# First layer: TensorE's second fill of a chunk moved ahead of the state term

## The chip, the cores and the metric

The kernel runs on one core of a Trainium2 chip. The number that counts is the device time of one execution in microseconds (us). The kernel before takes 4570.49 us, the median of three runs (4569.2 to 4575.73 us).

## The reference

The program is two layers over a tensor x of 8 images, 512 channels, 32 x 32 places. Only the first layer is touched. It normalises x by groups, takes every place as a token (1024 tokens an image), and runs a state-space block over the tokens of each image in order:

```python
xn = (t - mu) * lax.rsqrt(var + EPS) * ln_w + ln_b
zxbcdt = jnp.einsum('blc,dc->bld', xn, in_proj_w)        # z (1024), xBC (1152), dt (16)
conv = lax.conv_general_dilated(xBC ...)                  # 4 taps, per channel
xBC = jax.nn.silu(conv + conv1d_b)                        # xh (1024), Bm (64), Cm (64)
dt = jax.nn.softplus(dt + dt_bias);  A = -jnp.exp(A_log)
def step(h, inp):                                         # scan over the tokens
    dA = jnp.exp(dtt * A)
    h = h * dA[..., None, None] + jnp.einsum('bh,bhp,bs->bhps', dtt, xt, Bt)
    y = jnp.einsum('bhps,bs->bhp', h, Ct)
y = ys + D[None, None, :, None] * xh
y = y * jax.nn.silu(z);  y = y * lax.rsqrt(jnp.mean(y * y, -1, keepdims=True) + EPS) * rms_w
out = einsum(y, out_proj_w), then a 1x1 convolution, batch norm, relu, and x is added
```

The second layer (linear attention, then a mixture of 32 experts) is the same in both kernels.

## The kernel before, in words

The 8192 tokens go by in 16 sets of 512 tokens (`t` in the code), two sets an image; `p`, 0 or 1, is the half of the image. Each set has two jobs. The A job is the input side: load and normalise the tokens, transpose them, project them with the input weights, convolve. The B job is the scan, done in four chunks of 128 tokens, `c` = 0 to 3. A product inside the chunk stands for what its own tokens add to each other (`a0` to `a3` and `d0` to `d3`), and the state `st` carries what earlier chunks add. The A job of set t+1 and the z projections of set t are spread as *fills* between the steps of the B job of set t.

For each engine a list of names gives the order of its steps in a chunk, and a table says which units of the A job stand at each fill `F1`, `F2`, ... of each chunk. Nothing else sets the order: an engine walks its list and stands still where a step waits for a semaphore, with all that follows queued behind it. TensorE's list is `PE_ORDER` (line 299), its table `PE_FILL`. The names that matter here:

- `e0`, `e1`: spread decays into two PSUM banks (L653); `xa`, `xb`: transpose x (L658); `gb`: B and C of the chunk (L662, L663)
- `a0` to `a3`: the exponents inside the chunk, four banks (L668); ScalarE makes `es` of them (L795, L797), and VectorE multiplies by `gm` (L969)
- `dx`: D times x into the accumulator `psY` (named `yacc` in the profile), 8 products (L672); it waits for VectorE's `yg` of the chunk before
- `yo`: the state term, 8 products `bd` times `ce` added into `psY` (L677). It waits for VectorE's `ce` (L957) and ScalarE's `bd` (L808)
- `d0` to `d3`: the products inside the chunk, added into `psY` (L639), each of which waits for VectorE's `m0` to `m3` (L969)
- `Oss`, `Oout`: the norm's sum (L695) and output product (L700) of the chunk before; `st`: the new state (L685)
- units of the fills: `z0` to `z7`, `x0` to `x8` and `dt` are projections of 12 matmuls each (L590 to L592); `n0` to `n3` transpose the next tokens (L603) and wait for VectorE's `gn` (L845); `b0` to `b3` transpose the normalised tokens back (L609); `t3` transposes the running sums (L623)

The fill `F2` on TensorE holds `z2 n0 n1` in chunk 0, `b0 b1 b2 b3` in chunk 1, `x3` in chunk 2 and `t3 x8` in chunk 3. In the last set the A job is absent, so only `z2` is left.

Six PSUM banks are given out in turn, in the order of the units in `PE_ORDER`. `dx`, `yo` and `d0` to `d3` take none of them. A unit may write its bank once the unit that had it last has been read: `b0` follows `xa` of chunk 1, `b1` follows `xb`, `b2` follows `e1`, `b3` follows `gb`. After `b0` comes ScalarE's scaling into `xnf` and its copy `xnh` (L735, L737), then VectorE's difference `xnl` (L862), and only then may ScalarE scale `b1`, and so on to `b3`. ScalarE takes this run of four after `a1`, VectorE after `m0` and `m1`, and both take it ahead of the work on `a2`. `dt` and `x0` in chunk 1's `F4` need the last `xnl`.

Of the kernel before, what the change touches and what calls it, by code (L numbers as in the profile page):

```python
# [62 lines left out]
def first_layer(nc, io, consts, keep, debug=None):  # L63

    ctx = ExitStack()
    with ctx:
        def sb(name, shape, dt=F32):
            return ctx.enter_context(nc.sbuf_tensor(name, shape, dt))

        def sem(name):  # L70
            return ctx.enter_context(nc.semaphore(name))
# [214 lines left out]
        st = sb("st", [P, NZ, HD])  # L286
# [9 lines left out]
        DTV, WEND = range(2)  # L296
        dts = tha

        PE_ORDER = "e0 xa xb e1 gb a0 F1 a1 dx yo F2 d0 a2 Oss Oout d1 a3 F3 d2 st F4 d3 F5".split()
        PE_FILL = {(0, "F1"): "z0 z1", (0, "F2"): "z2 n0 n1", (0, "F3"): "z3 n2 n3 z4", (0, "F4"): "z5 z6", (0, "F5"): "z7",  # L300
                   (1, "F2"): "b0 b1 b2 b3", (1, "F4"): "dt x0", (1, "F5"): "dT x1",
                   (2, "F1"): "x2", (2, "F2"): "x3", (2, "F3"): "cs x4", (2, "F4"): "x5", (2, "F5"): "x6",
# [16 lines left out]
        def fill(table, c, s):  # L319
            return table.get((c, s), "").split()  # L320

        units = []
        for c in range(CH):
            for s in PE_ORDER:
                if s[0] == "F":
# [31 lines left out]
        flat = lambda order, table: [u for c in range(CH) for s in order for u in fill(table, c, s) if u[0] != "z"]  # L357
        peA = Count(sem("pe_a"), flat(PE_ORDER, PE_FILL))
        peZ = Count(sem("pe_z"), [f"z{d}" for d in range(NZ)])
        peB = Count(sem("pe_b"), per_chunk(*[s for s in PE_ORDER if s[0] not in "FO"]))  # L360
        peO = Count(sem("pe_o"), per_chunk("ss", "out"))
# [35 lines left out]
        def walk(engine, order, table, stage_a, stage_z, stage_b, stage_o, before=None):  # L397

            if before:
                before()  # L400
            for n in flat(order, table):
                stage_a(0, 0, n, PRO)

            def slot(t, p, mode):
                for c in range(CH):
                    for s in order:
                        if s[0] == "F":
                            for u in fill(table, c, s):
                                if u[0] == "z":
                                    stage_z(t, p, int(u[1:]), mode)  # L410
                                elif mode != LAST:
                                    stage_a(t + 1, 1 - p, u, mode)
                        elif s[0] != "O":
                            stage_b(t, p, s, c, mode)
                        elif c:
                            stage_o(t, p, s, c - 1, mode)
                        elif mode != FIRST:
                            stage_o(t - 1, 1 - p, s, CH - 1, mode)
            slot(0, 0, FIRST)
            for b in range(NB - 1):  # L420
                slot(b * 2 + 1, 1, STEADY)
                slot(b * 2 + 2, 0, STEADY)
            slot(NBLK - 1, 1, LAST)
            for s in order:
                if s[0] == "O":
                    stage_o(NBLK - 1, 1, s, CH - 1, END)
# [10 lines left out]
        with nc.Block() as block:  # L437
# [112 lines left out]
            def _(pe):  # L550
# [151 lines left out]

                walk(pe, PE_ORDER, PE_FILL, stage_a, stage_z, stage_b, stage_o)

# [295 lines left out]
def attention(nc, io, consts):  # L1000
# [3 lines left out]
    with ctx:  # L1004
# [3 lines left out]
        def sem(name):  # L1008
# [57 lines left out]

        PE_ORDER = """o0 x6- r5- o1 T0_0+ T1_0+ T2_0+ T3_0+ x7- r6- K0_0+ w4 K1_0+ w5 V0_0+ o2 w6 V1_0+ w7 r7- Q0_0+ Q1_0+ o3 Q2_0+ x0 Q3_0+ o4
                      T0_1+ T1_1+ T2_1+ T3_1+ x1 r0 K0_1+ o5 K1_1+ x2 r1 V0_1+ V1_1+ Q0_1+ o6 D+ Q1_1+ x3 r2 Q2_1+ z0+ o7 Q3_1+ x4 r3
# [9 lines left out]
        def periods(order):  # L1078

            for x in order:  # L1080
                if x[-1] == "+":
                    yield 0, x[:-1]
            for t in range(NB):
                for x in order:
                    if x[-1] == "+":
                        if t + 1 < NB:
                            yield t + 1, x[:-1]
                    elif x[-1] == "-":
                        if t:
                            yield t - 1, x[:-1]  # L1090
                    else:
                        yield t, x
            for x in order:
                if x[-1] == "-":
                    yield NB - 1, x[:-1]
# [9 lines left out]
        RING = 4  # L1105
        ring_at = {u: i for i, u in enumerate(u for u in periods(PE_ORDER) if u[1][0] in "TKVQDzw")}
        ring_units = list(ring_at)
# [866 lines left out]
def program(nc, io):  # L1974
    ctx = ExitStack()
    with ctx:
        def sb(name, shape, dt=F32):
            return ctx.enter_context(nc.sbuf_tensor(name, shape, dt))
        consts = {k: sb("k_" + k, [P, P]) for k in _CONSTS1}
        first_layer(nc, io, consts, None)  # L1980
        consts["probs"] = sb("probs", [P, NT // 4])
        attention(nc, io, consts)
        keep = {"wur": sb("wur", [P, 2, FF]), "wuh": sb("wuh", [P, KC, FF], F32R), "wul": sb("wul", [P, KC, FF], F32R), "wdr": sb("wdr", [P, 4, 2, C]), "slot": sb("slot", [P, 2]),
                "rowi": sb("rowi", [P, 2 * E], I32), "blkf": sb("blkf", [P, E, 2])}
        keep["wu_in"] = [ctx.enter_context(nc.semaphore(f"wu_in{i}")) for i in range(2)]
        keep["wd_in"] = [ctx.enter_context(nc.semaphore(f"wd_in{i}")) for i in range(4)]
        routing(nc, io, consts, keep)
        experts(nc, io, consts, keep)
# [63 lines left out]
```

How the kernel before makes its waits and increments, by code:

```python
    def wait(self, engine, t, name, back=0):  # L54
        engine.wait_ge(self.sem, (t + (2 - back)) * self.n + self.at[name] + 1)
# [82 lines left out]
                @block.sync  # L138
                def _(sp):
                    with sp.Fori(0, NB // 2) as h:
                        for q in range(2):
                            sp.wait_ge(gx_used, 2 * h + q + 1)
                            sp.dma_start(gx[:, q], io["x_ch"][bass.ds(2 * h + q, 1)].rearrange("b (k p) n -> p (b k) n", p=P)).then_inc(gx_ins[q], 16)
                    sp.wait_ge(win_hi, 2)
                    sp.dma_start(wsplit[:, :, 0].rearrange("t p n -> p t n"), winh[:, :, :].bitcast(F32)).then_inc(ws_out, 16)
                    sp.wait_ge(win_lo, 1)
                    sp.dma_start(wsplit[:, :, 1].rearrange("t p n -> p t n"), win[:, :, :]).then_inc(ws_out, 16)
                    sp.wait_ge(ws_out, 32)
# [1 line left out]
                @block.gpsimd  # L150
                def _(pool):
                    for dst, src in loads:
                        pool.dma_start(dst, src).then_inc(w_in, 16)
                    nc.gpsimd.memset(nhalf[:, :], -0.5).then_inc(p_s, 1)
                    pool.wait_ge(p_s, 1)
                    nc.gpsimd.memset(csN[32:64, :, :], 1.0).then_inc(p_m, 1)
                    pool.wait_ge(p_m, 1)
                    nc.gpsimd.memset(bd[:, :, :], 0.0).then_inc(p_m, 1)
                    pool.wait_ge(p_m, 2)
                    pool.wait_ge(w_in, 16 * len(loads))
                    pool.wait_ge(p_s, 1)
```

## Time and profile before

| | |
|---|---|
| median of three runs | 4570.49 us |
| the profiled execution's own time | 4570.91 us |
| its span, first to last instruction | 4569.1 us |
| TensorE busy | 4018.8 us (88%) |
| VectorE busy | 2775.0 us (61%) |
| ScalarE busy | 1690.2 us (37%) |
| GpSimd busy | 818.3 us (18%) |
| mean granted TensorE clock | 0.941 |

PE is TensorE's matmuls, PEld its weight loads, DVE VectorE, ACT ScalarE, POOL GpSimd. A busy share near 90% means that TensorE is the engine to look at, but matmuls overlap in the trace and their ends are modelled, so the shares do not say how much a gap is worth. The granted clock is a share of TensorE's full 2.4 GHz; 0.5 is its other level, 1.2 GHz. The span has three parts: setup up to about 184 us, the 16 sets of the first layer up to about 2356 us, and the second layer.

### The profile page before, as it was taken

To read this page: it belongs to the slowest core of one execution; us is meant where nothing else is said; L and a number is where in the kernel's file an instruction comes from. 1 tells how busy PE (TensorE), PEld (TensorE's weight loads), DVE (VectorE), ACT (ScalarE), POOL (GpSimd) and SP (SyncE) were. 2 spreads that over 40 slices of the span, in tenths; PEclk is the share of its full clock that TensorE was granted. 3 is DMA by queue.
4 is the path that set the end of the run, shared out by engine and by line. 5 is a ranking of instruction groups with operands and counts; after the bars stand their busy time and mean duration, and the time that the engine had idled before them with its cause. 6 is when DMAs were issued, how large, how long until landed. Compare 5 with 4: busy or idle time off the path is not lost. (4 is left out here: it accounts for less than half of the span.)

```text
span 4569.1 us, 55301 instructions
## 1 busy us (share of the span) xinstructions
PE 4018.8 (88%) x19160; PEld 2834.8 (62%) x19160; DVE 2775.0 (61%) x5240; ACT 1690.2 (37%) x2714; POOL 818.3 (18%) x985
## 2 busy tenths in 40 slices
PE   2699999999999999999958999999912999999998
PEld 1466666666666666666635666666511777777776
DVE  5576666776666776666735666666664544555553
ACT  1344444444444444444422222222201444444442
POOL 3111122111121111212110000000011122212221
PEclk9799999999999999999979999999955999999999
DMA  8322222322322322322220111111112455555553
GB/s 315 101 96 87 98 99 89 104 92 84 102 93 85 109 87 89 102 89 94 79 95 7 57 58 58 57 57 57 67 44 61 147 148 135 163 154 153 144 139 83
DMA packets 162511, 454.56 MB, mean 99 GB/s; under 512 B 21784, under 2 KB 24168, under 8 KB 161856
## 3 DMA queue, kind: packets, MB, share of 16 engines
q1 hardware_dynamic: 143824, 402.47, 26.0%
q0 software_dynamic: 18416, 48.55, 5.2%
q8 instruction: 161, 2.64, 0.2%
q14 instruction: 110, 0.90, 0.1%
HBM read 372.00 MB, written 79.44 MB: 99 GB/s over the span
## 5 line engine op out<-in xcount | busy, mean ns | idle before, releaser
L590 PE MATMUL ring<-xnh,wt 128*128 128x512 f32 x1152 | 489.6, 425 | 9.3 <-ACT xnh L737 6.5
L591 PE MATMUL ring<-xnl,wt 128*128 128x512 f32 x1152 | 463.8, 403 | 0.0
L592 PE MATMUL ring<-xnh,wt 128*128 128x512 f32 x1152 | 463.5, 402 | 0.0
L700 PE MATMUL ring<-wcf,yb 128*128 128x512 f32 x1024 | 458.0, 600 | 0.0
L929 DVE SCALAR_TENSOR_TENSOR cv<-raw,cw,cv 128x512 f32<-128x512 f32 x432 | 354.9, 822 | 93.1 <-ACT cv L773 77.6
L969 DVE TENSOR_TENSOR es<-es,gm 128x512 f32<-128x512 f32 x256 | 206.5, 812 | 326.4 <-ACT es L797 326.3
L1847 ACT CAST wdh<-wdr 128x1024 fp32r<-128x1024 f32 x176 | 184.2, 1048 | 471.1 <-PE psD L1832 289.3
L700 PEld LDWEIGHTS ring<-wcf,yb 128*128 128x128 f32 x1024 | 190.8, 191 | 215.9 <-issue 215.9
L1917 DVE TENSOR_TENSOR wdl<-wdr,wdh 128x1024 fp32r<-128x1024 f32 x176 | 215.2, 1224 | 178.2 <-ACT wdh L1847 178.2
L1945 DVE TENSOR_TENSOR al<-av,ah 128x512 fp32r<-128x512 f32 (+1 forms) x176 | 121.8, 692 | 326.1 <-ACT ah L1864 326.1
L590 PEld LDWEIGHTS ring<-xnh,wt 128*128 128x128 f32 x1152 | 224.7, 195 | 113.8 <-issue 50.5
L1817 PE MATMUL psU<-xgh,wuh 128*128 128x512 f32 (+1 forms) x704 | 281.0, 399 | 11.1 <-DVE xgl L1926 11.1
L1830 PE MATMUL psD<-wdh,ah 128*128 128x512 f32 x704 | 282.7, 402 | 0.0
L1818 PE MATMUL psU<-xgl,wuh 128*128 128x512 f32 (+1 forms) x704 | 278.7, 396 | 0.0
L1832 PE MATMUL psD<-wdh,al 128*128 128x512 f32 x704 | 278.7, 396 | 0.0
L1819 PE MATMUL psU<-xgh,wul 128*128 128x512 f32 (+1 forms) x704 | 278.2, 395 | 0.0
L1831 PE MATMUL psD<-wdl,ah 128*128 128x512 f32 x704 | 278.0, 395 | 0.0
L592 PEld LDWEIGHTS ring<-xnh,wt 128*128 128x128 f32 x1152 | 224.1, 195 | 52.5
L591 PEld LDWEIGHTS ring<-xnl,wt 128*128 128x128 f32 x1152 | 224.9, 195 | 41.9
L1230 PE MATMUL qR<-hTh,wh 128*128 128x512 f32 x512 | 225.5, 440 | 28.5 <-DVE hTl L1366 28.5
L1262 PE MATMUL qO<-wop,q 128*128 128x512 f32 x512 | 240.2, 613 | 1.2 <-DVE q L1417 1.2
L1318 ACT ACTIVATE er<-qR 128x512 f32<-128x512 f32 x96 | 57.4, 598 | 489.6 <-PE qR L1232 489.6
(309 smaller groups left out, 8102.6 us busy)
## 6 DMA issues: line engine op xcount, KB each, us to landing
wt<-win_split SPq DMA_DIRECT2D x288, 512.0 KB, 3.3
wdr<-in_w_down SPq DMA_DIRECT2D x176, 512.0 KB, 3.9
wur<-in_w_up SPq DMA_DIRECT2D x32, 682.5 KB, 5.3
rows<-xrow SPq DMA_DIRECT2D x64, 272.0 KB, 2.1
gx<-in_x_ch SPq DMA_DIRECT2D x8, 2048.0 KB, 14.3
xc<-in_x_ch SPq DMA_DIRECT2D x16, 1024.0 KB, 5.2
xres<-in_x_tok SPq DMA_DIRECT2D x64, 256.0 KB, 3.7
tokens<-xres SPq DMA_DIRECT2D x64, 256.0 KB, 2.0
```

The source lines that it names most:

```text
L590: nc.tensor.matmul(out[:, :], wt[:, s, 0, q], xnh[:, i, :], start=(i == 0), stop=False)
L591: nc.tensor.matmul(out[:, :], wt[:, s, 0, q], xnl[:, i, :], start=False, stop=False)
L592: mm = nc.tensor.matmul(out[:, :], wt[:, s, 1, q], xnh[:, i, :], start=False, stop=(i == KC - 1))
L700: mm = nc.tensor.matmul(out[:, :], yb[:, d, :], wcf[:, d, :], start=(d == 0), stop=(d == NZ - 1))
L929: dveA.inc(nc.vector.scalar_tensor_tensor(cv[:, d % 3], raw[:, d % 2, j:j + BLK], cw[:, d, j:j + 1], cv[:, d % 3], ALU.mult, ALU.add), f"c ...
L1262: mm = nc.tensor.matmul(psO[c % 2][:, :], q[:, p, k, c * P:(c + 1) * P], wop[:, p, k, :], start=(k == 0), stop=(k == KC - 1))
L1817: nc.tensor.matmul(bank[0:m, :], wuh[:, k, fs], xh[:, k, :], start=(k == 0), stop=False)
L1818: nc.tensor.matmul(bank[0:m, :], wuh[:, k, fs], xl[:, k, :], start=False, stop=False)
L1819: mm = nc.tensor.matmul(bank[0:m, :], wul[:, k, fs], xh[:, k, :], start=False, stop=(k == KC - 1))
L1830: nc.tensor.matmul(psD[b][:, :], ah[:, f, ts], wdh[:, r, e, :], start=(f == 0), stop=False)
L1831: nc.tensor.matmul(psD[b][:, :], ah[:, f, ts], wdl[:, r, e, :], start=False, stop=False)
L1832: mm = nc.tensor.matmul(psD[b][:, :], al[:, f, ts], wdh[:, r, e, :], start=False, stop=(f == FT - 1))
```

## The change

In `PE_ORDER` of the first layer `F2` and `yo` change places.

```diff
-        PE_ORDER = "e0 xa xb e1 gb a0 F1 a1 dx yo F2 d0 a2 Oss Oout d1 a3 F3 d2 st F4 d3 F5".split()
+        PE_ORDER = "e0 xa xb e1 gb a0 F1 a1 dx F2 yo d0 a2 Oss Oout d1 a3 F3 d2 st F4 d3 F5".split()
```

No instruction is added or removed. Only TensorE's order differs; those of VectorE, ScalarE, GpSimd and SyncE are word for word the same. `yo` takes no bank, so every unit keeps the bank that it had.

TensorE in chunk 1 of a set before, from `gb` to the output product (`x` and a number: that many in a row):

```order
 L662 MATMUL ring<-cm,bm 128x128
 L663 MATMUL ring<-k_ident,bm 128x64
 L668 MATMUL ring<-rhsA,csN 128x512 x2
 L672 MATMUL yacc<-xs,ddiag 128x128 x8
 L677 MATMUL yacc<-ce,bd 128x128 x8
 L609 MATMUL ring<-k_ident,tn 128x128 x16
 L639 MATMUL yacc<-es,xdt 64x128 x4
```

and the same place now:

```order
 L662 MATMUL ring<-cm,bm 128x128
 L663 MATMUL ring<-k_ident,bm 128x64
 L668 MATMUL ring<-rhsA,csN 128x512 x2
 L672 MATMUL yacc<-xs,ddiag 128x128 x8
 L609 MATMUL ring<-k_ident,tn 128x128 x16
 L677 MATMUL yacc<-ce,bd 128x128 x8
 L639 MATMUL yacc<-es,xdt 64x128 x4
```

The 16 transposes of `b0` to `b3` now stand between `dx` and the state term.

TensorE in chunk 0 of a set, the piece of the difference that ends the state term's move (the lines with - are the last of `z2`, and `n0` and `n1`, where they stood):

```order
-L591 MATMUL ring<-xnl,wt 128x512
-L592 MATMUL ring<-xnh,wt 128x512
-L590 MATMUL ring<-xnh,wt 128x512
-L591 MATMUL ring<-xnl,wt 128x512
-L592 MATMUL ring<-xnh,wt 128x512
-L603 MATMUL ring<-k_ident,xc 128x128 x8
 L639 MATMUL yacc<-es,xdt 64x128 x4
 L668 MATMUL ring<-rhsA,csN 128x512
```

Here the projection `z2` and the transposes `n0` and `n1` now come before the state term, so `n0` comes earlier by one state term and the state term later by a whole fill.

## Rows read from the trace of the kernel before

**Rows 1.** The page: the span and the busy time by engine.

```profile
span 4569.1 us, 55301 instructions
PE 4018.8 (88%) x19160; PEld 2834.8 (62%) x19160; DVE 2775.0 (61%) x5240; ACT 1690.2 (37%) x2714; POOL 818.3 (18%) x985
```

**Rows 2.** Grouped lines of TensorE, 184 to 2356 us: instructions | busy us, mean ns | idle before.

```profile
L677 PE MATMUL yacc<-ce,bd 128*128 128x128 f32 x1024 | 136.5, 290 | 40.9 <-DVE ce L957 39.4 <-ACT bd L808 0.8
L609 PE MATMUL ring<-k_ident,tn 128*128 128x128 f32 x240 | 31.1, 286 | 0.0
```

**Rows 3.** Timeline, TensorE, chunk 1 of a set: start us, us, engine, line, instructions [idle before].

```profile
1190.68 2.05 PE L672 MATMUL yacc<-xs,ddiag 128*128 128x128 f32 x16 [0.33 <-DVE yb L983]
1194.96 2.05 PE L677 MATMUL yacc<-ce,bd 128*128 128x128 f32 x16 [2.23 <-DVE ce L957]
1196.85 1.91 PE L609 MATMUL ring<-k_ident,tn 128*128 128x128 f32 x16
1198.69 0.66 PE L639 MATMUL yacc<-es,xdt 128*64 128x128 f32 x8
...
1207.79 0.66 PE L639 MATMUL yacc<-es,xdt 128*64 128x128 f32 x8
```

**Rows 4.** Timeline, VectorE, the same chunk.

```profile
1192.33 0.68 DVE L952 TENSOR_TENSOR xw<-ring,smb 128x512 f32<-128x512 f32 x1
...
1193.26 1.64 DVE L957 TENSOR_TENSOR ce<-ce,cm 128x1024 f32<-128x1024 f32 x1
1194.83 2.07 DVE L969 TENSOR_TENSOR es<-es,gm 128x512 f32<-128x512 f32 x2
1198.94 0.69 DVE L862 TENSOR_TENSOR xnl<-xnf,xnh 128x512 fp32r<-128x512 f32 x1 [2.04 <-ACT xnh L737]
...
1206.85 0.69 DVE L969 TENSOR_TENSOR es<-es,gm 128x512 f32<-128x512 f32 x1 [0.46 <-ACT es L797]
```

**Rows 5.** Timeline, ScalarE, the same chunk.

```profile
1194.18 0.63 ACT L797 ACTIVATE es<-es 128x512 f32<-128x512 f32 x1
1197.48 0.78 ACT L735 ACTIVATE xnf<-ring,lnb,lnw 128x512 f32<-128x512 f32 x1 [2.67 <-PE ring L609]
```

**Rows 6.** Timeline, GpSimd, the same chunk.

```profile
1196.31 1.49 POOL L531 TENSOR_TENSOR st<-st,etot 128x512 f32<-128x512 f32 x1
```

**Rows 7.** Windows from the state term on, three sets; the third last number is the granted clock.

```profile
244.70:249.70 5.00, 5.00 (x30) 5.00 (x31) 1.92 (x2) 1.20 (x2) 2.75 (x3) 0.66 0.00 0
516.20:521.20 5.00, 4.97 (x44) 4.41 (x45) 2.67 (x3) 1.59 (x3) 2.80 (x3) 1.00 0.00 0
...
2282.30:2287.30 5.00, 4.99 (x28) 3.93 (x29) 1.95 (x2) 0.60 (x1) 2.77 (x3) 0.66 0.00 0
```

**Rows 8.** Windows of 8 us after the wait at a set's start, three sets.

```profile
468.50:476.50 8.00, 7.97 (x40) 6.20 (x41) 8.00 (x12) 5.32 (x9) 5.09 (x5) 1.00 0.71 241
602.90:610.90 8.00, 8.00 (x28) 6.01 (x28) 8.00 (x12) 3.90 (x6) 4.59 (x4) 0.79 0.72 226
1006.70:1014.70 8.00, 7.97 (x22) 6.04 (x23) 8.00 (x12) 3.89 (x6) 4.68 (x5) 0.57 0.51 171
```

**Rows 9.** Timeline, VectorE: chunk 3's `ce`, and the first convolution of a set.

```profile
1123.22 1.21 DVE L957 TENSOR_TENSOR ce<-ce,cm 128x1024 f32<-128x1024 f32 x1
...
1216.39 2.32 DVE L929 SCALAR_TENSOR_TENSOR cv<-raw,cw,cv 128x512 f32<-128x512 f32 x3 [4.50 <-ACT cv L773]
```

**Rows 10.** Timeline, TensorE: chunk 3's state term; transposes and wait at a set's start.

```profile
1124.48 2.05 PE L677 MATMUL yacc<-ce,bd 128*128 128x128 f32 x16 [0.28 <-DVE ce L957]
...
1276.70 1.13 PE L658 MATMUL ring<-k_ident,xs 128*128 128x128 f32 x8
...
1279.93 0.79 PE L662 MATMUL ring<-cm,bm 64*128 64x128 f32 x2 [1.77 <-DVE st L974]
```

**Rows 11.** Timeline, chunk 0 of a set: VectorE's `gn`, TensorE's `n0` and `n1`.

```profile
1013.82 2.78 DVE L845 TENSOR_SCALAR xc<-xc,gnab 128x512 f32<-128x512 f32 x4
...
1023.00 1.03 PE L603 MATMUL ring<-k_ident,xc 128*128 128x128 f32 x8
```

## The prediction

> **What bounds the kernel now.** I read the page first: TensorE is busy for 88% of the span, no other engine for more than 61% [rows 1]. Then TensorE's idle time, line by line, in the first layer. The longest is before the state term `yo` (L677): 40.9 us, of which 39.4 us end with VectorE's `ce` [rows 2]. Then the timeline, to see where these lie. In each of the 16 sets, chunk 1 has a wait of 2.23 us before `yo` [rows 3]; 16 x 2.23 = 35.7 us, the bulk of the 40.9. Chunk 0 has none, because its `F1` gives TensorE 24 matmuls while VectorE works. In chunk 1 `F1` is empty, so TensorE arrives at `yo` early. Chunk 3 has waits of about 0.28 us in some sets [rows 10]; the rest lies in the last set.
>
> Two more views matter. The windows give the granted clock: right after that wait it averages 0.66 over 5 us in 7 of the 16 sets and 1.00 in the other nine [rows 7], where the first and the last of the seven stand and one of the nine. 0.66 is a mixture of the two levels, 1.2 and 2.4 GHz: 0.34 x 5 us = 1.70 us of work lost each time. Before each of these falls TensorE had stood for 2.23 us. The second is who sets the time in the rest of a set. In chunk 1 VectorE waits 4.50 us for the first convolution's input, which comes from TensorE's `x0` by way of ScalarE [rows 9]. From there VectorE works almost without a gap to the set's end, where TensorE waits 1.77 us for VectorE's state sum [rows 10]. So the loop that sets the time is: TensorE from the set's start through chunk 1 to `x0`, then VectorE from `x0` to the end of the set. A gain on TensorE counts if it lies before `x0`; later it only makes the waits at the end longer.
>
> **The change part by part.** It costs no instruction. In every chunk one fill goes ahead of `yo`, and `d0` follows `yo`.
>
> Chunk 1, 15 sets. The last set has no A job; the trace counts 240 = 15 x 16 back transposes (L609) [rows 2], so only 15 have `b0` to `b3` to put there. Before, with the full clock: `dx` runs from 1190.68 to 1192.73 by its modelled end (it passes the last of its products on some 0.15 us sooner, as `yo` does: 2.05 us long, 1.89 us to the next start); then the wait of 2.23 us; `yo` from 1194.96 to 1196.85; the transposes from 1196.85 to 1198.69, which is 1.84 us; `d0` at 1198.69 [rows 3]. Now the transposes start at about 1192.6. Can they? `b0`'s bank was freed by the reading of `xa`, which VectorE ends before it begins its last `xw` at 1192.33. `b1`'s is freed when that `xw` ends, at 1193.01 at the latest, and `b1` comes a quarter of 1.84 us after `b0`, at about 1193.1. `b3`'s is free before `ce` begins at 1193.26, and `b3` comes at about 1194.0 [rows 4]. `b2`'s was read by ScalarE before `a1`. So they run through and end at about 1194.5; `ce` still lets `yo` go at 1194.96, since nothing on VectorE moves ahead of it. A wait of about 0.4 us is left. `d0` then follows at 1196.85 in place of 1198.69: 1.84 us gained. `m0`, which `d0` needs, is the first of a pair that starts at 1194.83 and takes 2.07 us together [rows 4], so it is there. What is covered is the transposes, not the wait: 15 x 1.84 = 27.6 us.
>
> What is late next? ScalarE is free at 1194.81 and now waited for `b0` until 1197.48 [rows 5]. It will start `xnf` at about 1194.8. VectorE's first `xnl` then waits for its own pair `m0`, `m1`, which ends at 1196.90 with its tail, against 1198.94 before: 2.0 us earlier [rows 4]. The run of four is tied up between the two engines and shifts as a whole, so `m2`, at 1206.85, comes 2.0 us earlier too, and TensorE's `d2`, at 1207.79 [rows 3], can come 1.84 us earlier. Two things could spoil that. GpSimd's decay of the state now runs beside the first `xnl` (1196.31 for 1.49 us) [rows 6]. The nearest rows for what that costs VectorE are `ce`, 1.64 us beside GpSimd in this chunk [rows 4] against 1.21 us in chunk 3 [rows 9], and I take 0.3 us here, which the slack between `m2`'s end (1207.54) and `d2` (1207.79), 0.25 us, plus the 0.16 us gained, about covers. At worst it costs 0.43 x 15 = 6.5 us; a gain there is excluded, since the work is the same. With the whole 1.84 us kept, `x0` and all after it shift by it.
>
> The clock, chunk 1. Six of the seven slow stretches lie in the 15 sets. With a stand of 0.4 us in place of 2.23 us I expect none of them: the 0.28 us in chunk 3 [rows 10] is followed by none, nor is the 0.33 us before `dx` [rows 3] by itself. 6 x 1.70 = 10.2 us. The bounds: none saved, or all; a loss is the fourth rival.
>
> On this the Trainium skill says something that speaks against the change ("TensorE: Matmul & The Clock Gate", Part 4, PE-mode transpose): in transpose mode the clock gate does not count the array as busy in the same way. The trace bears this out in part: at a set's start 8 transposes stand ahead of the wait of 1.77 us [rows 10], and there slow stretches follow in 14 of 15 sets, more often than after the longer wait of chunk 1. By this rule `F2`'s transposes would be no cover for the clock and the sum would be 27.6 us alone; that is a rival below.
>
> The clock, set starts. The wait of 1.77 us is not touched, and neither is its cause. What follows it in 8 us is a clock of 1.00 once, 0.79 in 10 sets and 0.57 in four ([rows 8] has one of each): 0, 1.7 or 3.4 us lost, 10 x 1.7 + 4 x 3.4 = 30.6 us in all. Which of the three a set gets shifts with its time; I take no change. The bounds are all of them gone, -30.6 us, and all at the 3.4, +20.4 us; both ends would need 15 sets to fall alike, and I allow 12 us to either side.
>
> Chunk 0. `n0` now comes one `yo` earlier, at about 1021.1 in place of 1023.00, and needs `gn`, which VectorE ends at 1016.60 [rows 11]. 4.5 us of cover: no wait. If it were gone, each set would lose up to 1.84 us. `yo` ends where `F2` ended before, and `d0` is unmoved. Nobody else waits for `yo` until the next chunk's `E0` and `bd` on ScalarE, more than 20 us on.
>
> Chunks 2 and 3. The projections `x3`, `t3` and `x8` come 1.84 us earlier, but ScalarE is then still busy with work that waits for VectorE. The 0.28 us before chunk 3's `yo` vanish and come back at the set's end, since VectorE sets the time there. Nothing, 0 to -2 us.
>
> The sum: the profiled execution's 4570.91 - 27.6 - 10.2 = 4533.1 us. It lies 0.4 us above the median of the runs, so 4532.7 against the median; I say 4532.
>
> **The rivals.**
> - The clock falls as before. For it: the set starts, where transposes and a wait together are followed by slow stretches nearly always [rows 8, 10]. Against it: in the 15 sets the transposes are TensorE work at the full rate of issue. Only the 27.6 us are gained: 4570.5 - 27.6 = 4543.
> - VectorE gives nothing back. If the set were VectorE's from start to end, TensorE's gain would return as a longer wait at the next set's start, 1.77 + 1.84 us. For it: VectorE is almost gapless in chunks 2 and 3. Against: its 4.50 us before the first convolution [rows 9]. No change: about 4570.
> - A fill blocks what it was put in front of. `n0` waits for `gn`, or `b1` and `b3` for their banks, and `yo` is queued behind. Priced at one `yo` in chunk 0 of 15 sets it takes the gain back, 27.6 of 37.8 us: about 4560. Against it stand the 4.5 us [rows 11].
> - Slower: the clock gets worse in chunk 1. If 1.84 us of transposes with the rest of the wait count as standing still in every set, not in six of 15, and the fall lasts as long as the worst at a set's start (3.4 us lost, [rows 8]), it costs 15 x 3.4 - 10.2 = 40.8 us against 27.6 gained: 4570.5 + 13.2 = 4584. It decides from 12 of the 15 sets on (12 x 3.4 = 40.8 lost, 37.8 to be had). For it, the one set start in each pair that falls so deep; against, that the deep fall never followed the 2.23 us of chunk 1.
>
> **How the numbers follow.** My forecast 0.70, the clock as before 0.13, VectorE 0.07, a blocking fill 0.05, slower 0.05. The range: from the forecast 12 us down for set starts that go well and some more, 4517; upward over the clock rival with the 6.5 us of the late `m2`, 4549. That leaves out under 2 in 10. A measurement of this kernel can tell about 0.2%, 9 us, from no change. Faster by more: forecast, clock, and half of the blocking fill, with a little taken off, 0.86. Within: 0.09. Slower: 0.05.
>
> **What would show it.** In the changed kernel's timeline of chunk 1: the back transposes right behind `dx`, then `yo` after some 0.4 us in place of 2.23, and `d0` 1.9 us after `yo` starts. The idle time before L677 falls from 40.9 to 8 to 12 us (15 x 0.4, the last set's 2.23 and the rest). The granted clock after chunk 1's `yo` is 1.00 in all of the 15 sets, and the wait of 1.77 us at set starts has the same length. It is wrong if that wait has grown, if L609, L603 or L639 show new idle time, or if slow stretches follow the transposes.

## The result

The changed kernel takes 4539.50 us, the median of six runs (4532.32 to 4544.52), against 4570.91 us, the median of six runs of the kernel before (4564.0 to 4575.73). The ratio is 0.9935, with a 95% interval of 0.9925 to 0.9946: 31 us faster, 25 to 34 by the interval. The forecast was 4532, range 4517 to 4549. In a later session the same kernel gave 4539.3 us. Two executions of the kernel before in the session of experiments 1 to 4 took 12807 and 18198 us; the ratios leave them out.

The profiled execution spans 4536.2 us, 32.9 us less than before. The page looks the same at first sight:

```profile
span 4536.2 us, 55301 instructions
PE 4007.8 (88%) x19160; PEld 2827.2 (62%) x19160; DVE 2786.4 (61%) x5240; ACT 1687.8 (37%) x2714; POOL 820.9 (18%) x985
```

Every share is what it was [rows 1]. The grouped lines of TensorE in the first layer show the change (`L662` stands behind the wait at a set's start, `L639` are `d0` to `d3`):

```profile
L677 PE MATMUL yacc<-ce,bd 128*128 128x128 f32 x1024 | 127.6, 278 | 9.7 <-DVE ce L957 8.9 <-ACT bd L808 0.8
L609 PE MATMUL ring<-k_ident,tn 128*128 128x128 f32 x240 | 30.5, 276 | 0.0
L662 PE MATMUL ring<-cm,bm 64*128 64x128 f32 x128 | 30.2, 318 | 25.9 <-DVE st L974 25.9
L639 PE MATMUL yacc<-es,xdt 128*64 128x128 f32 x2048 | 168.8, 286 | 19.3 <-DVE es L969 19.3
```

and before, for the last two:

```profile
L662 PE MATMUL ring<-cm,bm 64*128 64x128 f32 x128 | 30.4, 319 | 26.5 <-DVE st L974 26.5
L639 PE MATMUL yacc<-es,xdt 128*64 128x128 f32 x2048 | 168.8, 286 | 11.5 <-DVE es L969 11.4
```

The idle time before the state term fell from 40.9 to 9.7 us [rows 2]. The wait at the sets' starts (L662) did not take its place: it is 1.77 us as before, and 1.10 us in the last set. But the idle time before `d0` to `d3` (L639) grew by 7.8 us. Some 3.2 us of it stand before chunk 1's `d2`, the rest before chunk 3's `d3`, which waits 1.19 us in place of 0.63 us in every second set.

Chunk 1 of a set on TensorE, from the timeline (start, length, engine, line, instructions, idle time before):

```profile
1173.67 2.05 PE L672 MATMUL yacc<-xs,ddiag 128*128 128x128 f32 x16 [0.32 <-DVE yb L983]
1175.56 2.03 PE L609 MATMUL ring<-k_ident,tn 128*128 128x128 f32 x16
1177.97 2.05 PE L677 MATMUL yacc<-ce,bd 128*128 128x128 f32 x16 [0.38 <-DVE ce L957]
1179.95 0.66 PE L639 MATMUL yacc<-es,xdt 128*64 128x128 f32 x8
...
1189.31 0.66 PE L639 MATMUL yacc<-es,xdt 128*64 128x128 f32 x8 [0.19 <-DVE es L969]
```

The transposes run in what was the wait. `yo` starts 4.30 us after `dx` (before: 4.28 [rows 3]); `d0` follows it 1.98 us later, where it took 3.73 us. One thing is new: TensorE waits 0.19 to 0.20 us for `m2` before `d2` in 14 of the 15 sets, and 0.47 us in one.

The same chunk on VectorE, and GpSimd's decay:

```profile
1177.84 2.08 DVE L969 TENSOR_TENSOR es<-es,gm 128x512 f32<-128x512 f32 x2
1179.84 1.53 DVE L862 TENSOR_TENSOR xnl<-xnf,xnh 128x512 fp32r<-128x512 f32 x1
1182.92 0.69 DVE L862 TENSOR_TENSOR xnl<-xnf,xnh 128x512 fp32r<-128x512 f32 x1 [1.55 <-ACT xnh L737]
...
1188.57 0.69 DVE L969 TENSOR_TENSOR es<-es,gm 128x512 f32<-128x512 f32 x1 [0.47 <-ACT es L797]
```

```profile
1179.33 1.48 POOL L531 TENSOR_TENSOR st<-st,etot 128x512 f32<-128x512 f32 x1
```

The first `xnl` takes 1.53 us, its three sisters 0.69 us each. That is the time in which GpSimd's decay runs.

The granted clock after chunk 1's `yo`, in the first set, in one in the middle and in the last set, which has no transposes (the columns as in [rows 7]):

```profile
244.10:249.10 5.00, 4.96 (x32) 3.48 (x33) 3.44 (x4) 2.57 (x4) 2.81 (x3) 1.00 0.00 0
1178.00:1183.00 5.00, 5.00 (x32) 3.52 (x33) 3.45 (x4) 2.50 (x4) 2.73 (x3) 1.00 0.00 0
2244.70:2249.70 5.00, 4.96 (x28) 4.20 (x29) 1.98 (x2) 0.37 (x1) 2.80 (x3) 0.66 0.00 0
```

The 15 sets with transposes have no slow stretch there; six of them had one before. The last set still waits 2.23 us and still has one.

**Where the 32.9 us are.** I measured every set of both traces in three pieces; a slow stretch is one in which the granted clock is at its lower level. All figures are differences of starts in the timelines.

| piece | before | after | over the layer |
|---|---|---|---|
| chunk 1's `dx` to the convolution of `x0`, full clock | 25.71 us | 24.24 us | 15 x 1.47 = 22.0 us gained |
| the same where a slow stretch follows `yo` | 27.35 us, in 6 of 15 sets | none | 6 x 1.64 = 9.8 us gained |
| set start (L662) to chunk 1's `dx`, above its 43.36 us without a slow stretch, in the 15 sets after the first | 26.7 us | 19.6 us | 7.1 us gained |
| the convolution of `x0` to the next set's start | 65.22 and 63.31 us by turns | 65.25 and 63.53 us | 15 pieces, 1.8 us lost |

These give 37.1 us. The last norm product of the first layer starts at 2308.24 us in place of 2345.72 us: 37.5 us. The rest of the program, in which nothing was changed, took 2228.0 us in this trace and 2223.4 us in that of before: 4.6 us lost again. The granted clock over that part averages 0.91 in place of 0.92.

### The profile page after: what moved, and what is told of

Same layout as the page of the kernel before. It is cut to its first block and busy times, and to the rows that moved or that the text cites. A ratio compares the mean times of both kernels' runs of the same rounds, so it can differ in the third digit from the quotient of the medians.

```text
span 4536.2 us, 55301 instructions
## 1 busy us (share of the span) xinstructions
PE 4007.8 (88%) x19160; PEld 2827.2 (62%) x19160; DVE 2786.4 (61%) x5240; ACT 1687.8 (37%) x2714; POOL 820.9 (18%) x985
```

## The experiments

Every kernel here was run five times beside the kernel before, those of experiments 2 and 3 eleven times. In the profiles of variants the line numbers are a few higher; the tile names are the same.

**1 and 2. Which chunk holds the gain.** TensorE's order per chunk:

```diff
+                    seq = list(order)
+                    if order is PE_ORDER and c not in (1,):        # second kernel: (0, 2, 3)
+                        i = seq.index("F2")
+                        seq[i:i + 2] = ["yo", "F2"]
-                    for s in order:
+                    for s in seq:
```

Chunk 1 alone:

> The swap of F2 and yo in chunk 1 alone; chunks 0, 2 and 3 keep yo ahead of F2, no work is left out. Theory: all of the gain lies in chunk 1, through the transposes that leave TensorE's path (1.47 us by 15 sets = 22 us in the trace after) and through the slow stretches that no longer follow the wait (6 x 1.64 = 10 us). So this kernel takes the whole gain: 31 us below the kernel before, 4540 +- 5. Rival: the fills moved in chunks 0, 2 and 3 carry a part of it; then it gains clearly less than 31 us.

Measured: 4534.2 us against 4572.1 us, ratio 0.9918 (0.9905 to 0.9932), 38 us faster.

The other three chunks alone:

> The swap in chunks 0, 2 and 3 alone, chunk 1 as before; no work left out. Theory: no gain, 4571 +- 5, with the wait of 2.23 us before chunk 1's yo still in all 16 sets and some 6 or 7 slow stretches after it. Rival (the other chunks carry a part): the missing part of 31 us shows here.

Measured: 4579.6 us against 4572.1 us, ratio 1.0020 (1.0010 to 1.0029), 7.5 us slower by the medians. The wait of 2.23 us was there, and eight slow stretches after it. So chunk 1 holds the whole gain, and the other three together cost time. I had not expected that for either kernel.

**3. Filling the wait without moving work.** The order of before, and ahead of chunk 1's `yo`:

```diff
                     if s == "yo":
+                        if c == 1 and mode != LAST:
+                            for k in range(KC):
+                                free(("A", f"b{k}"), t, mode)
+                                for q in range(CH):
+                                    nc.tensor.transpose(bank("A", f"b{k}")[:, q * P:(q + 1) * P], tn[:, q, k * P:(k + 1) * P], ident[:, :])
                         dveB.wait(pe, t, f"ce_{c}")
```

> The order of before, but in chunk 1 TensorE does the 16 transposes of b0 to b3 once more, ahead of yo, into the same banks, where the real ones overwrite them. So the wait of 2.23 us is filled with TensorE work of 1.9 us, and no work leaves the path. Theory (two parts, clock and moved work): only the clock's part is gained, 6 x 1.64 = 10 us, so about 4561, with no slow stretch after chunk 1's yo in the 15 sets. Rival A: the filled wait does not matter to the clock (slow stretches go by something else, or transposes do not count as work): no gain, 4571, slow stretches in 5 to 7 of 15 sets. Rival B: the clock is worth more than it seems by the rows (more than 15 us).

Measured: 4564.3 us against 4572.1 us, ratio 0.9981 (0.9972 to 0.9990): 4.6 to 13 us faster, 7.8 us by the medians. The timeline of TensorE shows the transposes twice, with the wait filled:

```profile
1052.65 2.03 PE L678 MATMUL ring<-k_ident,tn 128*128 128x128 f32 x16
1055.06 2.05 PE L682 MATMUL yacc<-ce,bd 128*128 128x128 f32 x16 [0.37 <-DVE ce L962]
1056.95 1.91 PE L609 MATMUL ring<-k_ident,tn 128*128 128x128 f32 x16
```

From `dx` to the convolution of `x0` it is 25.72 us in all sets (once 25.84), the full-clock value of before, and no slow stretch follows `yo` in the 15 sets. TensorE does 240 transposes more and the kernel is faster. Rival A falls, and so does B. Over all twelve traces of this case it is the same: in the ten in which transposes fill this wait, none of the 15 sets has a slow stretch there; in the two with the wait, 6 and 7 of the 15 have one. The first two terms of the sum, moved work and clock, are separate, and the clock's is what its rows say.

**4. Why `m2` is late.** The changed kernel with, on GpSimd in chunk 1, the decay behind the reciprocal root:

```diff
+        POOL_ORDER_1 = "s0 Ot F1 Or dec F2".split()
...
-                    for s in order:
+                    for s in (POOL_ORDER_1 if order is POOL_ORDER and c == 1 else order):
```

> The changed kernel, and GpSimd's decay of the state (dec) in chunk 1 moved from right behind the sums of squares to behind its reciprocal root; no work left out. Theory: the first xnl of chunk 1 takes 1.53 us because GpSimd's decay runs beside it; freed of it, it takes 0.69 us, m2 is 0.8 us earlier, the wait of 0.19 us before d2 goes, and the convolution of x0 comes 0.19 to 0.35 us earlier in each of 15 sets: 3 to 5 us below the changed kernel, 4535 +- 5; the trace decides more sharply than the time. Rival: the length of xnl has another cause (its own wait for ScalarE's copy): it stays 1.53 us and nothing is gained.

Measured: 4541.0 us against 4572.1 us, ratio 0.9936 (0.9923 to 0.9950), no better than the changed kernel's 4539.5 us. VectorE's rows:

```profile
1042.58 2.08 DVE L970 TENSOR_TENSOR es<-es,gm 128x512 f32<-128x512 f32 x2
1044.58 0.68 DVE L863 TENSOR_TENSOR xnl<-xnf,xnh 128x512 fp32r<-128x512 f32 x1
```

The first `xnl` takes 0.68 us, the wait before `d2` is gone, and `dx` to the convolution takes 23.98 us, 0.26 us less in each set, as expected. That the decay beside it lengthens the first `xnl`, and with it makes `m2` late, is shown. The time did not follow: 4541.0 us lies outside the 4535 +- 5 us that I had expected, and a gain of 3.9 us by rows was not to be seen in the medians. In this trace every second set's start has a slow stretch of the deep kind, 0.57 over 8 us; by the starts the sets lose 20.7 us there, against 19.6 us in the changed kernel. That covers about 1 us; the rest stays open, and the runs of one kernel lie up to 12 us apart.

**5 and 6. Do the other chunks really cost?** The changed kernel and chunk 1 alone once more, in one session.

> The changed kernel itself once more, beside the kernel with the swap in chunk 1 alone, to see whether the other chunks cost anything. By the runs so far: the swap in the other chunks alone came out 8.5 us slower than before, the swap in chunk 1 alone 38 us faster, the whole change 31 us faster. Theory: the other chunks cost something, 1.2 to 1.7 us by VectorE's rows (0.2 us in every second set) and some us by deeper slow stretches at set starts; the changed kernel is 3 to 8 us slower than chunk 1 alone in the same session. Rival: they cost nothing that lasts, and the 8.5 us and the 7 us between sessions are chance; the two agree within 3 us.

Measured: 4539.3 us, ratio 0.9932 (0.9918 to 0.9945).

> The swap in chunk 1 alone once more, the partner of the run above: 3 to 8 us below the changed kernel by the theory, within 3 us of it by the rival.

Measured: 4535.5 us, ratio 0.9922 (0.9908 to 0.9935). The difference of 3.8 us agrees in sign and size with the 5.3 us between the sessions, but the intervals overlap.

**7 and 8. Which of them.** The list of chunks in the edit of experiment 1 becomes `(0, 1, 2)`, then `(1, 3)`.

> The swap in chunks 0, 1 and 2, chunk 3 as before; no work left out. Theory: it is chunk 3 that costs: d3 comes sooner there, its multiplication on VectorE (m3) runs beside GpSimd's reciprocal root, which takes 0.93 us in place of 0.55 us and holds up the output sum, 0.2 us in every second set, and with it the slow stretches at set starts fall deeper. So this kernel behaves as chunk 1 alone: from the convolution of x0 to the next set's start 63.3 us, and 4535 +- 3. Rival: the cost lies in chunks 0 or 2, and this kernel takes 63.5 us there and 4539.

Measured: 4534.7 us, ratio 0.9921 (0.9907 to 0.9935).

> The swap in chunks 1 and 3 alone; no work left out. Theory: the cost of the other chunks is all here: 63.5 us from the convolution to the next set's start in every second set, and 4539 +- 3. Rival: 63.3 us and 4535.

Measured: 4539.5 us, ratio 0.9929 (0.9916 to 0.9943). In the three series with chunk 3 swapped (the changed kernel twice, and this one) the median lies at 4539.3 to 4539.5 us; in the three series in which chunk 1 is swapped and chunk 3 is not, at 4534.2 to 4535.5 us. From the convolution to the next set's start it takes 63.5 us in every second set with chunk 3 swapped, 63.3 us without. GpSimd and VectorE at the end of chunk 3 in the changed kernel:

```profile
1256.30 0.93 POOL L545 TENSOR_TENSOR rr<-rr,nhalf 128x1 f32<-128x1 f32 x1 [12.65 <-DVE rr L987]
```

```profile
1256.14 0.68 DVE L969 TENSOR_TENSOR es<-es,gm 128x512 f32<-128x512 f32 x1
1257.33 0.76 DVE L992 SCALAR_TENSOR_TENSOR ring<-ring,rr,bias_bc 128x512 f32<-128x512 f32 x1 [0.51 <-POOL rr L545]
```

And GpSimd with chunk 1 alone swapped:

```profile
1259.25 0.55 POOL L549 TENSOR_TENSOR rr<-rr,nhalf 128x1 f32<-128x1 f32 x1 [12.65 <-DVE rr L991]
```

```profile
1259.52 0.69 DVE L973 TENSOR_TENSOR es<-es,gm 128x512 f32<-128x512 f32 x1 [0.34 <-ACT es L801]
1260.12 0.75 DVE L996 SCALAR_TENSOR_TENSOR ring<-ring,rr,bias_bc 128x512 f32<-128x512 f32 x1
```

The reciprocal root takes 0.93 us in place of 0.55 us when `m3` comes early enough to run beside it, and VectorE's output sum waits for it. That explains 0.22 us x 7 = 1.5 us. The other 3 us of the 4.5 are not explained. The six traces do not put them in the first layer: its last norm product starts at 2308.2, 2311.2 and 2314.5 us with chunk 3 swapped, at 2309.1, 2310.2 and 2311.9 us without, 1.0 us apart in the mean. What follows, where the kernels do not differ, took 2228.0, 2229.0 and 2222.3 us against 2225.0, 2220.0 and 2220.0 us, 4.8 us apart. Three traces of a kind are few, and why the second layer should differ is not shown.

**9 and 10. The wait that is left.** The changed kernel, with chunk 0's `z0` issued ahead of `gb`, in its old bank:

```diff
+                        if order is PE_ORDER and c == 0 and s == "gb":
+                            stage_z(t, p, 0, mode)
                         if s[0] == "F":
                             for u in fill(table, c, s):
+                                if order is PE_ORDER and u == "z0":
+                                    continue
```

> The changed kernel, with chunk 0's first z projection (z0, 12 matmuls) taken out of F1 and issued ahead of gb, into the bank that it had; no work left out. It fills the wait of 1.77 us for VectorE's state sum at each set's start. Theory: that wait lies on the path (TensorE from the set's start to x0), so 15 x 1.77 = 26.6 us come off, and the slow stretches after it (26 us of work lost in the changed kernel's trace) shrink, most of them gone: 4490, and 4513 if they stay. Rival: GpSimd and ScalarE, which get a0 and gb 1 us later, hold up yo or Oss in chunk 0, and the wait comes back there: 4535.

Measured: 4501.2 us against 4572.5 us, ratio 0.9841 (0.9828 to 0.9854): 71 us faster than before, 38 us faster than the change. TensorE at a set's start:

```profile
1246.05 0.50 PE L594 MATMUL ring<-xnh,wt 128*128 128x512 f32 x1
...
1248.99 0.49 PE L666 MATMUL ring<-cm,bm 64*128 64x128 f32 x2
...
1250.35 0.50 PE L594 MATMUL ring<-xnh,wt 128*128 128x512 f32 x1 [0.60 <-DVE xw L956]
```

The wait of 1.77 us before L662 is gone; 0.60 us come back before `z1`, whose bank VectorE has not yet read. It falls between my two numbers, 4490 and 4513, and not because half of the stretches stayed. The length of a set without a slow stretch went from 132.85 to 131.95 us: 0.9 us, or some 14 us over 15 sets, where I had counted 26.6. The rest of the gain is the clock: eleven slow stretches at set starts became four.

The three together: `z0` ahead, chunk 1 alone swapped, the decay later.

> z0 ahead of gb, the swap of F2 and yo in chunk 1 alone, and GpSimd's decay of chunk 1 behind its reciprocal root; no work left out. By the rows: the kernel above, less 0.26 us in each of 15 sets (3.9 us) for the decay, less 1 to 2 us for the other chunks: 4485 if the slow stretches at set starts go, 4508 if they stay. Rival: with z0 gone from F1, chunk 0's yo, which here stands ahead of F2, waits for VectorE's ce, and a part is lost again (up to 1 us in a set).

Measured: 4494.1 us against 4572.5 us, ratio 0.9827 (0.9813 to 0.9840), the fastest: 78 us below the kernel before. The clock at a set's start:

```profile
1240.00:1248.00 8.00, 7.42 (x34) 5.30 (x34) 7.94 (x13) 4.82 (x8) 2.41 (x2) 1.00 0.72 260
```

Between 221 us, early in the first set, and 2217 us no slow stretch is left. I had given 4485 us for this case, with the whole 1.77 us of each set taken off; the 0.57 us or so that TensorE still waits before `z1` in each of 15 sets, 8.6 us, stood in no term. That is about the miss of 9 us, but no run shows it apart from the rest.

## Why the prediction was right, and where it missed

- **What bounds.** Right, in the form of two halves of a set. In the set of [rows 3] and in the same set after, VectorE's timeline from the convolution of `x0` on was the same to 0.02 us for 58 us; only its start had moved. "Almost without a gap" was too strong, since VectorE is idle for 7 to 8 us of the 63 to 65, but the gaps are within 0.2 us the same in both traces. A gain ahead of `x0` comes through in full.
- **The transposes, 27.6 us.** The mechanism was right, the term was too large: 22.0 us, 1.47 us a set in place of 1.84. The step that failed is "what is late next": I allowed GpSimd's decay 0.3 us on the first `xnl` and held that the slack covers it. It cost 0.84 us, and 0.19 us of it reached TensorE before `d2`. Without it the gain would be 1.73 us a set (experiment 4); the rest, about 0.1 us, is `d0`, 1.98 us behind `yo` in place of 1.89. My worst case, a loss of 0.43 us a set, held: 0.37 us were lost.
- **The clock in chunk 1, 10.2 us.** Right: none of the six stretches is left, 9.8 us by the rows, and experiment 3 shows the term alone. The rival that transposes are no cover for the clock is dead; it would have needed slow stretches among the 15 sets. The Trainium skill ("TensorE: Matmul & The Clock Gate", Part 4, PE-mode transpose) says that transposes do not count as busy in the same way for the clock. Here the measurement differs, and it decides: with 16 transposes and a stand of 0.37 us where 2.23 us were idle, the clock stayed at 1.00 in all 15 sets. Whether products would hold it better was not run. The slower rival's argument had a misreading in it: the deep falls were at four of the 15 set starts, not at one of each pair.
- **The set starts, no change, 12 us to either side.** The bounds held. 7.1 us were gained in this trace, 2.5 us in its repeat. No step of mine foresaw a gain here; it is luck.
- **Chunks 2 and 3, 0 to -2 us.** Wrong in sign. I looked only at whether TensorE's earlier work would be used and said that the 0.28 us would come back as a wait. I did not ask what an earlier `d3` and `m3` would run into: the medians are about 4.5 us higher with chunk 3 swapped, of which 1.5 us are explained by rows. The sign of being wrong that I had named for L639 came up here and before chunk 1's `d2`.
- **The second layer.** It stood in no term. Over twelve traces the time behind the first layer's last norm product ranged from 2219.5 to 2229.0 us with the same instructions; between these two it was 4.6 us against the change.
- **The sum.** It had 37.8 us; the trace has 32.9. From the one to the other: 5.6 us less for the transposes, 0.4 less for the clock in chunk 1, 7.1 more for the set starts, 1.8 less behind `x0`, 4.6 less in the second layer, and 0.4 more for what the table leaves out, most of it the setup. So two things that I had not forecast, the set starts and the second layer, cancelled in part. With neither, the trace would have gained 30.4 us; with the second layer's loss alone, 25.8 us, about 4545 us, still in the range but nearer to the clock rival's 4543 than to 4532. The medians differ by 31 us.
- **The slower rival and the blocking fill.** No new idle time before L609 or L603, and `n0` never waited: the 4.5 us of cover held.

## What to carry to other kernels

Work that is ready belongs in front of a step that waits, if the queue is in order: it comes off the path at its own length, not at the wait's. A wait on TensorE costs a second time when the clock falls behind it, and here even useless work in it paid. But move only the place that waits (here chunk 1): the same swap where nothing waited brought nothing, and made VectorE and GpSimd meet.

## What the runs showed of the hardware

- **VectorE beside GpSimd.** A subtraction of two SBUF tiles of 128x512 took 0.69 us alone and 1.53 us beside GpSimd's product of the same size. GpSimd's product took 1.48 us there and 1.03 us where experiment 4 put it, with VectorE idle. GpSimd's power on one column took 0.55 us alone and 0.93 us beside VectorE's product. The Trainium skill ("GPSIMD Engine Reference", Specifications) says that GpSimd shares its SBUF interfaces with VectorE and that they contend where the VectorE instruction has two SBUF inputs; both cases here are of that kind, and GpSimd is held up too.
- **The clock behind TensorE's waits.** In the trace of before it fell to 1.2 GHz behind 7 of 16 stands of 2.23 us in chunk 1, and behind 14 of 15 of 1.77 us at sets' starts, where transposes and a stand of 0.63 us go before. In the changed kernel it did not fall behind stands of 0.4 us after 16 transposes in any of 15 sets.
- **Slow stretches fall into patterns.** In experiment 4 they came at every second set's start, eight times in a row, and each of the deep kind (0.57 over 8 us). In the trace of experiment 2 the first layer ends 8.0 us later than before, with the waits of before in chunk 1. The move of chunk 3's fill explains 1.8 us by rows; 3.6 us more are lost at set starts, 1.5 us by one slow stretch more in chunk 1 and 1.9 us in the last set; the setup took 0.9 us less. So a small change in the length of a set can go with a larger loss by the clock; what decides where and how deep it falls stays open.
